# Norm products of channel attention: weights of 64 columns in place of 32

## The edit

Each period's 128 norm products with 32 channels as weights become 64 products with 64 channels. The sums land in the same places.

```diff
                     for t in range(4 * j, 4 * j + 4):
                         for q in range(2):
-                            for g in range(4):
-                                last = nc.tensor.matmul(norm_sums[32 * g:32 * g + 32, q, :, t],
-                                                        sq[:, t, g // 2, 64 * q + 32 * (g % 2):64 * q + 32 * (g % 2) + 32],
-                                                        block_ones[:], start=True, stop=True)
+                            for h in range(2):
+                                last = nc.tensor.matmul(norm_sums[64 * h:64 * h + 64, q, :, t],
+                                                        sq[:, t, h, 64 * q:64 * q + 64], block_ones[:],
+                                                        start=True, stop=True)
                     if j == 3:
                         last.then_inc(norm_full, 1)
```

## What the kernel has to compute

```python
q = _l2norm(split(x_tri @ Wq))
k = _l2norm(split(x_tri @ Wk))
v = split(x_tri @ Wv)
attn = jnp.einsum('bnhdm,bnhem->bnhde', q, k) * rescale[None, None]
attn = jax.nn.softmax(attn, axis=-1)
x0 = jnp.einsum('bnhde,bnhem->bnhdm', attn, v)
```

## Baseline

| what | value |
|---|---|
| time, median of 3 runs | 4260.69 us (4252.36 to 4266.28) |
| profiled execution: own time | 4244.61 us |
| profiled execution: span | 4242.9 us |
| mean granted TensorE clock | 0.954 of full speed |
| PE busy | 3751.9 us (88%) |
| DVE busy | 2733.6 us (64%) |
| ACT busy | 2379.6 us (56%) |
| POOL busy | 1593.6 us (38%) |
| instructions in all | 153132 |

### One profiled run, no edit

The page is one execution under the profiler, slowest core; times in us unless marked ns, Lnnn a source line. Parts: engine busy times, 40 slices in busy tenths (PEclk is TensorE's granted clock), DMA queues, the critical chain, the costliest instruction groups (busy, mean ns, idle before and its releaser), DMA issues. The chain is left out here.

```text
span 4242.9 us, 153132 instructions
## 1 busy us (share of the span) xinstructions
PE 3751.9 (88%) x69392; PEld 2329.2 (55%) x69392; DVE 2733.6 (64%) x3200; ACT 2379.6 (56%) x3721; POOL 1593.6 (38%) x1125
## 2 busy tenths in 40 slices
PE   4797767899999999999999999999999999789998
PEld 1343335666666666666666666666666666533333
DVE  5655525667676776676667676676676766546666
ACT  2454435666666666666666666666666666422322
POOL 0000001545554555455455554455555454600000
PEclk9898888999999999999999999999999999999999
DMA  6675432132323232222223232222223223199999
GB/s 245 237 278 214 181 137 49 38 66 49 70 48 65 50 70 57 54 61 60 57 48 67 55 62 57 57 63 54 57 57 70 57 48 67 32 338 404 404 405 360
DMA packets 738168, 514.39 MB, mean 121 GB/s; under 512 B 610464, under 2 KB 612640, under 8 KB 727328
## 3 DMA queue, kind: packets, MB, share of 16 engines
q1 hardware_dynamic: 694048, 370.88, 31.7%
q10 hardware_dynamic: 34816, 67.12, 4.1%
q0 software_dynamic: 8704, 67.11, 3.9%
HBM read 303.19 MB, written 201.85 MB: 119 GB/s over the span
## 5 line engine op out<-in xcount | busy, mean ns | idle before, releaser
L700 DVE SCALAR_TENSOR_TENSOR psum<-m_h,m_tap_w,psum 128x1024 f32<-128x1024 f32 x1024 | 1320.3, 1289 | 33.7
L497 POOL TENSOR_TENSOR m_hi<-m_hi,m_xc 128x1024 f32<-128x1024 f32 x128 | 303.3, 2369 | 766.4 <-ACT m_hi L549 766.4
L503 POOL TENSOR_TENSOR m_sq<-m_qk 128x512 f32<-128x512 f32 x256 | 266.6, 1041 | 705.8 <-ACT m_qk L579 705.8
L1052 PE MATMUL psum<-i_z_sb,i_idct_h 128*128 128x512 f32 x1024 | 457.3, 600 | 57.2 <-DMA i_z_sb<-z_dram 57.2
L275 PE MATMUL psum<-f_xn,f_dct_h 128*128 128x512 f32 x1024 | 450.9, 604 | 12.8 <-ACT f_xn L235 12.8
L579 ACT ACTIVATE m_qk<-psum 128x512 f32<-128x512 f32 x512 | 309.2, 604 | 159.5 <-PE psum L835 159.5
L835 PEld LDWEIGHTS psum<-m_wqk,m_xd 64*128 64x128 f32 x4096 | 260.5, 191 | 249.0 <-ACT m_qk L579 168.0
L835 PE MATMUL psum<-m_wqk,m_xd 64*128 64x128 f32 x4096 | 306.0, 288 | 97.3 <-ACT m_qk L579 68.5
L1052 PEld LDWEIGHTS psum<-i_z_sb,i_idct_h 128*128 128x128 f32 x1024 | 190.4, 191 | 324.1 <-issue 323.2
L814 PE MATMUL psum<-m_dct_w,m_y_st 128*128 128x128 f32 x2560 | 336.7, 283 | 34.4 <-DMA m_y_st<-y_dram 34.4
L1087 ACT ACTIVATE i_x_sb<-i_x_sb,offset,gain 128x1024 f32<-128x1024 f32 x128 | 151.9, 1235 | 361.5 <-DMA i_x_sb<-x 361.5
(11 more groups left out here) (87 smaller groups left out, 6210.1 us busy)
## 6 DMA issues: line engine op xcount, KB each, us to landing
m_y_st<-y_dram SPq DMA_DIRECT2D x256, 320.0 KB, 5.5
f_x_sb<-x POOLq DMA_DIRECT2D x32, 2048.0 KB, 15.3
y_dram<-f_y_sb SPq DMA_DIRECT2D x64, 1024.0 KB, 6.9
z_dram<-m_out SPq DMA_DIRECT2D x256, 256.0 KB, 4.0
i_z_sb<-z_dram SPq DMA_DIRECT2D x256, 256.0 KB, 9.6
i_x_sb<-x SPq DMA_DIRECT2D x128, 512.0 KB, 11.6
result<-i_o_sb ACTq DMA_DIRECT2D x128, 512.0 KB, 7.6
m_coef<-coef SPq DMA_DIRECT2D x32, 512.0 KB, 6.4
```

The lines of the kernel that those rows point to most:

```text
L497: nc.gpsimd.tensor_tensor(part, part, xc[:, rows], ALU.add).then_inc(u_done, 1)
L503: nc.gpsimd.tensor_tensor(sq[:, 4 * j:4 * j + 4, 1, :], part, part, ALU.mult).then_inc(squared, 1)
L700: nc.vector.scalar_tensor_tensor(out=conv_acc, in0=rows, scalar=tap_w[:, t:t + 1], in1=conv_acc, op0=ALU.mult, op1=ALU.add).then_inc(tap_s ...
L1052: last = nc.tensor.matmul(psum[:, 2 * (n % 4) + q, :], idct_h[:, k, m * P:(m + 1) * P], z_sb[:, slot, k, q, :], start=(k == 0), stop=(k == 1))
```

## Forecast, written ahead of the run

The prediction took TensorE, nearly always busy in the mixing stage, as the bound. Longer bursts (+32 us) and fewer gaps (-45 us) gave -13 us, shifted to about 20 us less: 4240 us, between 4172 and 4300.

## Measured

The edit saved 1.7% of the run time.

| | before | after |
|---|---|---|
| time, median (4 runs each) | 4256.52 us | 4186.65 us |
| ratio of the times | | 0.983, interval 0.9806 to 0.9855 |
| span of the profiled execution | 4242.9 us | 4184.4 us |
| instructions | 153132 | 136748 |
| PE busy | 3751.9 us | 3819.5 us |

What follows compares the result with a forecast made beforehand.

Steps and rivals of the forecast that it cites:

- both terms of the sum: TensorE in the mixing stage: +32 us for longer norm bursts and -45 us for "issue" gaps that go, together -13 us.
- the last step to the fast side: From -13 us to about 20 us less, since a load pitch below 20 ns was held the likelier half of the uncertainty.
- Loads, not the issue of instructions, set the pace of a norm burst: Norm bursts: weight loads likelier set the pace; were issue the limit, a burst would halve, saving 77 us at most.
- A burst takes 0.25 us more, at two exposed bursts a period, +32 us: Norm bursts: wider loads lengthen each; only the first and fourth lack slack, 0.5 us a period over 64 periods.
- a bound from above: Norm loads of 64 columns: at most 30 ns apart, as at L922, whose products also move 64 columns.
- The slack that was foreseen: Second and third norm bursts: waits of 0.57 us for ScalarE and 0.37 us for GpSimd hide their added time.
- About half of the 87 us of gaps go, -45 us: "Issue" gaps ahead of norm (39.1 us) and score products (48.1 us): fewer matmuls and loads remove about half.
- The fear: "Issue" gaps may hang on the whole program's fetching and stay; part of the slower end, 4318 us; slower had chance 0.28.

## Afterwards

### Why the prediction was right in its direction and small in its sizes

The forecast was 4240 us, 20 us faster, in a range of 4172 to 4300; the measured time is 4186.65 us, 70 us faster. The range held it and the direction was right, but both terms of the sum were too small, the granted clock was not in it, and the last step to the fast side pointed the wrong way. The cost came out 34 us above its term, the gaps gave back 39 us more than theirs, and so two errors of opposite sign all but cancelled. That part is luck. What took the time beyond the forecast is what the sum did not have: the smaller gaps (10 us) and the granted clock (21 us), with some 9 us not assigned.

The main cause of the gain is the supply of instructions. In the stretch from the second product of queries and keys to the first scores, TensorE ran out of them, and the change takes 256 of them out of each period there. Idle gaps marked "issue" ahead of the norm and score products fell from 87.2 to 3.0 us. All 70 gaps of 0.5 us or more in the kernel before end 1.2 to 1.7 us after an instruction fetch has landed, each at the same place in the count of 256 instructions. The kernel before with 256 instructions a period fewer in the projection instead, at the same TensorE time, kept 82.5 us of gaps and came to 4241.4 us, 0.5% less than the kernel before. The changed kernel with 256 instructions a period put back ahead of the norms had 86 us of gaps again and took 4418.6 us.

Point by point:

- *Loads, not the issue of instructions, set the pace of a norm burst: right.* 64 loads of 32 columns took 0.64 us, 32 loads of 64 columns take 1.01 us. The proof is the kernel with half of the norm products at 32 columns: 32 loads in 0.61 us. With the length of the last load taken off (0.14 and 0.11 us), loads on two groups of columns start 28 ns apart at 64 columns, (1.01 - 0.14) / 31, and 16 ns apart at 32 columns, (0.61 - 0.11) / 31, so one column group takes a load every 56 or every 32 ns. The Trainium skill, "TensorE: Matmul & The Clock Gate", section "LDWEIGHTS (loading the stationary operand)", gives a load as P / 1.2 ns with P its columns, which makes 53 and 27 ns as an estimate; the spacing in the traces agrees within 6 ns, while the record of a single load lasts longer, 142 and 114 ns. That column groups are loaded side by side is shown by the kernel before: its 64 loads on four groups take 0.64 us, and half as many of the same width on two groups take 0.61 us. The Trainium skill, "TensorEngine Tiling (Array Packing)", section "Key Properties", says that tiles load and multiply in parallel, and the trace agrees.
- *A burst takes 0.25 us more, at two exposed bursts a period, +32 us: too small.* The forecast had loads of 64 columns 20 to 30 ns apart, with the 30 ns of the value products' loads (3.81 us for 128) as a bound from above, and moved the sum 7 us to the fast side for a spacing below 20 ns. A burst took 1.01 us of loads against 0.64, which is 32 ns for each of the 32 by the same division, so the bound did not hold and the spacing was on the slow side. The burst is 0.37 us longer, and the busy time of the norm products rose by 92.9 us over 64 periods. The slack that was foreseen is there: waits for ScalarE and GpSimd around the second to fourth bursts shrank by about 27 us (ahead of the query and key products, L835, for the squares from 24.3 to 14.2; ahead of the norm products, L859, for GpSimd from 18.3 to 3.9 and for ScalarE from 2.0 to 0). That leaves 66 us, twice the forecast. With half of the norm products left out, which gives the changed kernel's instruction count at 32 columns, the kernel took 4103 us: the width costs 83 us in all, and 35 us of these are seen in inverse products and transposes that ran at a higher clock.
- *About half of the 87 us of gaps go, -45 us: too small, and this is the step that missed by most.* The half was not derived from any row. The fear was that the fetching of the whole program sets them. All but 3 us went, 84 us. Smaller gaps of the same kind ahead of the inverse products, the transposes and the query and key products went as well, from 12.6 to 2.4 us.
- *What was left out: the granted clock.* A long gap is followed by TensorE at 1.2 GHz: in the kernel before all 8 gaps of 2 us or more have some of it in the 10 us behind them, and 30 of the 62 between 0.5 and 2 us; the one of 3.31 us had 12.6 us of it. Score and inverse products, which are the same in both kernels, are busy for 11.1 and 10.1 us less after the change. But the low clock does not need a gap marked "issue". Between 790 and 3550 us the kernel before spent 177 us at 1.2 GHz and the changed one still 140 us, and 29 of the 32 stretches of the latter have no such gap in the 8 us ahead, only the waits for ScalarE (1.0 and 0.2 us) that stand in every period. Most come once in two periods and begin at the end of the norm bursts or just behind them (0.66 on average from 2044 to 2049 us). With half of the norm products, at 32 columns, it is 41 us.

The sum from the two traces: +92.9 (norms) - 27 (waits that took up part of it) - 84.2 (gaps ahead of norms and scores) - 10.2 (other gaps) - 21.2 (scores and inverse products at a higher clock) = -50 us; the spans of the two profiled executions differ by 58.5 us (the medians by 70), so some 9 us are not assigned, 4 of busy and 5 of idle time. In all TensorE was busy for 67.6 us more and idle for 126.1 us less, which makes the 58.5 us. The other half of the question is where the gaps come from. With the y loads cut to one row of ten, the kernel before takes 4216.2 us and still has 73 us of gaps, but none in the norms is longer than 0.9 us; the changed kernel with the same cut takes 4175.6 us. So 26 to 29 of the 70 us come from fetches that meet a crowd of y packets, and 41 us from a supply that falls behind even without them. In the five longest gaps of the norms, 2.6 to 3.3 us, all under y traffic, the fetch started between 0.2 us before and 0.4 us after TensorE stopped; in the median of the 70 gaps it started 1.4 us before.

What limits one fetch (its latency, or how far ahead it is asked for) was not isolated. That the low clock is caused by the gap is read from their order in the traces and was not tested by itself. The rival is that the short norm products themselves lower it, and the stretches of low clock without an "issue" gap in the changed kernel speak for a share of that.

### What to carry to other kernels

Where TensorE idles with "issue" ahead of short products, count the instructions of that stretch: fewer and longer ones can pay even if they keep the engine busy longer. Here these products are busy for 93 us more and the kernel takes 70 us less. Fewer instructions elsewhere hardly help (4241 us, 0.5% less, for as many taken out 10 us earlier). Weigh the width of the loads against it: with the same count and loads half as wide (half of the sums left out) the kernel took 4103 us in place of 4187.

### What the runs showed of the hardware that was not expected

- TensorE's instructions come by DMA, 256 in a packet of 16 KB (16384 fewer instructions, 64 fewer packets), and TensorE resumes 1.2 to 1.7 us after the packet that it lacked has landed (70 of 70 gaps of 0.5 us or more).
- Such a packet can start late in a crowd of data packets: in the gap of 3.31 us it started 0.4 us after TensorE had stopped, and with small y loads the longest gap in the norms was 0.9 us.
- TensorE asks for 128 instructions in each norm burst of 0.64 us, and two packets of 256 never started less than 3.2 us apart in the mixing stage. The supply did not keep up over a few bursts: with the y loads cut to one row of ten 73 us of gaps stayed.
- A wait can be useful slack for that supply: work put into a wait of 1.01 us, 83.5 us of busy time in all, cost 232 us, with 151 us more of busy time on the same work at a lower clock.
- TensorE falls to 1.2 GHz without an "issue" gap, too: in the changed kernel 29 of 32 stretches of low clock between 790 and 3550 us had none in the 8 us ahead.
- At the low clock a burst of wide loads took 1.87 us against 1.10, one of narrow loads 1.04 against 0.70 us: narrow loads, under 10 ns apart at the full clock, lose less.
